# Weighted sums of two key chunks back to back at every second chunk, in a two-layer attention kernel

## What was changed

At an odd step no weighted sums are issued. At an even step from 2 on, behind that step's scores and maxima, the weighted sums of both chunks before are issued, one after the other. Behind the last step, the last two are issued. The order of ScalarE, its waits and the number of buffers stay as they are: the three-deep ring in this source is that of the maxima banks, and the probabilities keep their two buffers.

```diff
                     for m in tiles[1:]:
                         maxima(m)
-                    if step >= 1:
+                    if step >= 2 and step % 2 == 0:
+                        weighted(step - 2)
                         weighted(step - 1)
                     if kc in SHIFT_AT and grp + 1 < GROUPS:
                         shift_rows(2 * (grp + 1) + SHIFT_AT.index(kc))
...
+                weighted(STEPS - 2)
                 weighted(STEPS - 1)
                 to_queries(GROUPS - 1)
                 turn(QT - 1)
```

## The program it belongs to

```python
scores = jnp.einsum('bghnd,bhsd->bghns', q, k)      # B=4, 4 x 4 heads, N=2048, head 16
attn = jax.nn.softmax(scores / SCALE, axis=-1)
out = jnp.einsum('bghns,bhsd->bghnd', attn, v)
out = out.transpose(0, 3, 1, 2, 4).reshape(B, N, NUM_HEADS * HEAD_DIM)
return out @ Wo + bo
```

## Baseline

| | |
|---|---|
| Median of 3 runs | 4180.21 us |
| The profiled execution | 4171.41 us, span 4169.7 us |
| TensorE busy | 3959.6 us, 95% |
| VectorE busy | 3537.5 us, 85% |
| ScalarE busy | 2565.1 us, 62% |
| GpSimd busy | 720.8 us, 17% |
| Chain that ended last | PE 80%, DVE 15%, ACT 2%, POOL 2% |
| Weighted sums (L1261) | 1094.5 us busy, 8192 matmul records |
| Exponentials (L648) | 1984.7 us busy, 2048 instructions |
| Maxima reductions (L924) | 2424.0 us busy, 3904 instructions |

### Profiler output for the unedited kernel

One profiled execution on the slowest core, in us unless ns is written; L12 is line 12 of the kernel. 1 busy time (PEld: TensorE's weight loads), 2 busy tenths in 40 slices (PEclk: granted clock), 3 DMA queues, 4 the chain that ended last, 5 costly groups with the idle time before them and its releaser, 6 DMA issues.

```text
span 4169.7 us, 76467 instructions
## 1 busy us (share of the span) xinstructions
PE 3959.6 (95%) x30854; PEld 1587.1 (38%) x30854; DVE 3537.5 (85%) x6998; ACT 2565.1 (62%) x3330; POOL 720.8 (17%) x1373
## 2 busy tenths in 40 slices
PE   6998999999899899999989989999998998999999
PEld 4663222222566222222256622222226662222222
DVE  5887999996588899999568889999956888999995
ACT  2334777778333477777833347777773335777777
POOL 5451000000354100000045400000004540000000
PEclk9998999999999899999999989999999998999999
DMA  1000000000000000000000000000000000000000
GB/s 49 16 14 16 1 11 1 11 6 1 16 14 14 16 1 11 1 11 6 1 16 15 15 14 1 11 11 1 6 1 16 16 11 13 1 11 11 1 6 6
DMA packets 43408, 42.45 MB, mean 10 GB/s; under 512 B 8112, under 2 KB 42800, under 8 KB 43056
## 3 DMA queue, kind: packets, MB, share of 16 engines
q1 hardware_dynamic: 43056, 37.57, 2.9%
HBM read 20.78 MB, written 16.78 MB: 9 GB/s over the span
## 4 chain that ended last, share of the span: by engine, by line
PE 80%; DVE 15%; ACT 2%; POOL 2%; issue 1%; POOLq 0%; DVEq 0%; ACTq 0%
PE bank L1261 24%; PE bank L1173 15%; PE bank L1248 10%; PE bank L1251 10%; PE bank L1115 3%; DVE am L749 3%; PE bank L1124 3%; DVE mx L924 2%; PE bank L1050 2%; DVE osb L778 2%; ACT am L648 2%; PE bank L1092 1%; PE bank L1306 1%; PE bank L1077 1%; PE bank L1130 1%
## 5 line engine op out<-in xcount | busy, mean ns | idle before, releaser
L924 DVE TENSOR_REDUCE mx<-bank 128x1 f32<-128x512 f32 x3904 | 2424.0, 682 | 59.0 <-PE bank L1173 48.2
L648 ACT ACTIVATE am<-bank 128x1024 f32<-128x1024 f32 x2048 | 1984.7, 1021 | 617.8 <-PE bank L1251 613.0
L1261 PE MATMUL bank<-am,v 128*32 128x512 f32 x8192 | 1094.5, 606 | 2.6 <-ACT am L648 2.6
L1173 PE MATMUL bank<-k,q 64*128 64x512 bf16 x4096 | 811.0, 393 | 106.1 <-DVE mx L924 61.1
L1248 PE MATMUL bank<-q,k 64*128 64x512 bf16 x4096 | 784.4, 380 | 4.7 <-ACT am L648 0.3
L1251 PE MATMUL bank<-q,k 34*128 34x512 bf16 x4096 | 782.9, 379 | 0.0
L1173 PEld LDWEIGHTS bank<-k,q 64*128 64x128 bf16 x4096 | 197.2, 93 | 1234.9 <-DVE mx L924 1123.7
L487 POOL TENSOR_TENSOR qlow<-mmax,minus_one 128x8 bf16<-128x8 f32 x128 | 29.4, 229 | 2541.1 <-DVE mmax L928 2541.1
L1248 PEld LDWEIGHTS bank<-q,k 64*128 64x128 bf16 x4096 | 202.4, 95 | 241.6 <-ACT am L648 93.5
L1251 PEld LDWEIGHTS bank<-q,k 34*128 34x128 bf16 x4096 | 201.2, 95 | 208.2 <-issue 5.3
L1261 PEld LDWEIGHTS bank<-am,v 128*32 128x32 f32 x8192 | 161.4, 108 | 257.2 <-issue 247.6
(11 more groups left out here) (163 smaller groups left out, 3905.3 us busy)
## 6 DMA issues: line engine op xcount, KB each, us to landing
xin<-in_L_attn_x_dram SPq DMA_DIRECT2D x64, 128.0 KB, 2.0
xres_dram<-xn2T SPq DMA_DIRECT2D x64, 128.0 KB, 1.7
yt<-xres_dram SPq DMA_DIRECT2D x16, 512.0 KB, 3.8
out_dram<-yt SPq DMA_DIRECT2D x16, 512.0 KB, 2.9
wqkv<-in_L_attn_W_qkv_dram SPq DMA_DIRECT2D x1, 768.0 KB, 5.1
wu<-in_L_ffn_Wu_dram SPq DMA_DIRECT2D x2, 256.0 KB, 5.0
wve<-in_L_ffn_Wv_dram SPq DMA_DIRECT2D x2, 256.0 KB, 5.5
woe<-in_L_ffn_Wo_dram SPq DMA_DIRECT2D x1, 512.0 KB, 6.0
```

The source lines that it names most:

```text
L648: a.activation(probs[step % PROBS_RING][:, 2 * pair:2 * pair + 2, :], score_banks(entry), ACT.Exp, scale=HD ** -0.5).then_inc(s["s_read"], 1)
L924: v.reduce_max(mx[i][:, side, r, c:c + 1], m_bank(entry), AX_X).then_inc(s["m_read"], 1)
L1173: yield mm(banks_of_sides[side], q1[half, jj, at:at + P], k1[half, jj // 2, c * 512:(c + 1) * 512], start=True, stop=True)
L1261: last = mm(banks[HB * h:HB * (h + 1), O_BANK, :], v1[:, kc, grp % KV, :], probs[step % PROBS_RING][:, h, :], start=kc == 0, stop=kc == KC ...
```

## On the chip

New time over old: 1.1497, so slower.

The changed kernel takes 4802.26 us, the median of 4 runs (4800.66 to 4804.6); the kernel before took 4178.05 us beside it. The ratio is 1.1497, with a 95% interval of 1.1477 to 1.1517. The forecast was 4830 us, between 4640 and 4950.

A forecast was written before the change was run, and what follows sets the result against it. TensorE and VectorE were taken as full before; afterwards a loop through the late exponentials sets about 6.2 us per two steps against 4.98. 1.22 us times 512 is 625 us, plus some 25 us: 4830 us, between 4640 and 4950.

The forecast's parts named there:

- Before, TensorE and VectorE are both full: Attention before the change: TensorE has work almost all of a 2.49 us step, VectorE's four maxima take 2.51 us.
- The pair saves a switch, some 0.2 us per two steps: TensorE: one of two switches between scores' and sums' matmuls goes; VectorE would leave little of the 0.2 us standing.
- The exponentials can't start until the first sums of the pair are done: ScalarE, two probability buffers: exponentials of chunk s wait for the sums of s-2, before done a step earlier.
- Four exponentials in a row, 3.88 us, then the next scores, set the pace: Loop of two steps: exponentials 3.88 us, scores 0.43, maxima 0.3, first sums 0.95, handovers 0.3; 5.9 us against 4.98.
- an addition of 0.3 us: Neighbouring maxima pairs on three banks wait for a reduction and handover: 0.3 us more, so about 6.2 us per two steps.
- strongest way out: Way to be not slower: only the saved switches count, 0.2 us times 512, ending about 4080 us; 2% chance of faster.
- Some 25 us more at the shift transposes: Attention where the shift transposes use the same score banks: some 25 us on top of the loop's 625 us.
- 1.22 us: Predicted growth of two attention steps, from 4.98 to about 6.2 us; times 512 it gives 625 us.

## Afterwards

### Why the forecast of the time was right, and which of its steps was not

**The main cause.** Holding the weighted sums back for a pair starves ScalarE and VectorE, whose small rings of buffers carry them over one chunk's sums and not over two and a delay. It cost 624 us (4802.26 against 4178.05 us). 241 us of it is the wait of the exponentials for one of only two probability buffers: with a third buffer the paired kernel took 4561.21 us. The rest, some 380 us, is the pairing as such: with three buffers and sums just as late but one chunk at a time, it took 4179.05 us, the time before.

**"Before, TensorE and VectorE are both full": right.** A step took 2.49 us of which VectorE's four maxima fill 2.51 by its mean of 0.63 us. With maxima over half of their columns the kernel before fell to 4058.67 us, so VectorE was worth some 120 us there, and any gap cut into VectorE's work had to cost time at once.

**"The pair saves a switch, some 0.2 us per two steps": right in sign, a little too high.** The pair holds TensorE for 1.86 us until the next start, against twice 1.00, which is 0.14 us. No run got the benefit of it: in each one with pairs new waits were larger.

**"The exponentials can't start until the first sums of the pair are done": right.** ScalarE's idle time that the sums end is new, 1181.0 us in 508 waits, and no such wait was left with the third buffer.

**"Four exponentials in a row, 3.88 us, then the next scores, set the pace": wrong in composition.** In the pair read from the trace after the change the four took 3.77 us and ended at 3108.91, and the scores that needed the last one began at 3109.41, some 0.44 us after they could have. What ended last was the maxima path: after the second exponential and the odd chunk's scores, TensorE made maxima, waited 0.78 us for a reduction, and only then went on. The forecast had this as an addition of 0.3 us behind the four exponentials. It runs beside the last two of them and is longer. In only 92 of 504 such places in the trace did the fourth exponential hold the scores up, by 20 us in all. That the sum came so near is luck: it came to 6.2 us and the trace has 6.25 because what it counted in that place, two further exponentials (1.94 us) and 0.3 us for the maxima, was about as long as the way that was taken: 0.44 us for the odd chunk's scores, 1.16 us from maxima to maxima and 0.67 us to the even chunk's second scores, together 2.27 us. With maxima over half of their columns, and nothing else changed, the changed kernel fell by 176 us to 4625.97 us, which a chain of four exponentials alone doesn't allow.

**What the forecast did not see: a third buffer would not have saved it.** It laid the loss on the two probability buffers, and had the maxima as a small addition. With three buffers, two steps still took 5.74 us: eight reductions in 4.88 us and 0.86 us in which VectorE had nothing, because TensorE made no maxima for the 1.86 us of the pair and three banks hold no more than three. The Trainium skill, "Perfetto Trace Analysis", section "Optimization Strategy", says that a gap which returns regularly on an engine that should be full can mean too few buffers in SBUF or PSUM. The trace agrees that the gap returns: the 0.86 us came in each of the two pairs of steps read. No run gave the maxima more banks. The gap also went without one, when the sums came one chunk at a time, as late as before: VectorE then waited 51.2 us for maxima in the whole kernel, against 363.3 us in pairs.

**"In the strongest way out, late exponentials hide behind the pair and it ends at 4080 us; the scores' banks, two pairs, don't allow it": it did not happen.** With two probability buffers the exponentials started 1.13 us into the pair, when its first sums were done, and ran beside the last 0.73 us of it only. With three, the banks were the limit as said: two pairs of score banks let ScalarE take two exponentials during the pair of sums, and then it stands. With a third probability buffer and maxima over half of their columns it idled 1.60 us behind each pair; halving the exponentials there gave 139 us (4401.89 to 4262.44 us). The last 204 us over the 4058.67 us of the kernel before with the same short maxima stayed.

**"Some 25 us more at the shift transposes": right in sign, a little too high.** From one pair's sums to the next the traces of before and after differ by 1.27 us in the two plain intervals in the middle of a group, and by 1.36 and 1.37 us on average in the two with shift transposes: 0.1 us more at 128 places, some 12 us.

**The size.** 1.27 us more per two steps, times 512, would be 650 us, and 624 were measured; the forecast had 1.22 us, and 650 us in all. 1.27 us doesn't hold everywhere: in the interval in which TensorE transposes the sums of the group before, two steps took 5.88 us before and 6.66 after, only 0.78 us more. Over all the intervals between pairs the two traces differ by 613 us.

### What to carry to other kernels

Before putting work of one engine together to save a switch, compare the length of the block with what the rings of the other engines hold: here the block grew from 1.00 to 1.86 us to save 0.14, and three maxima banks and two pairs of score banks were enough for the short one. List every ring that the block feeds or frees, not just the one that the first wait names, and follow each loop to the instruction that ends last. Two producers of one ring that come to stand next to each other lose the cover of what stood between them: a latency of 0.5 us showed up here in full.

### What the runs showed that I had not expected

- Shortening the reductions from 512 to 256 columns took them from 682 to 420 ns, and still TensorE waited 0.52 us between neighbouring maxima. From one to the other it was 0.89 us with the short reductions (3005.90 to 3006.79) and 1.20 us with the long ones (3010.81 to 3012.01 in the kernel with three buffers), so some 0.5 us of either is the matmul and the handovers (0.89 less 0.42, 1.20 less 0.68), which a faster reduction doesn't touch.
- The saving of sums back to back is small beside the matmuls: 16 records took 1.92 us and 8 took 1.06 to 1.07. The Trainium skill, "TensorE: Matmul & The Clock Gate", section "Back-to-back issue gap", gives about 216 ns between isolated matmuls of 512 columns at the full clock, and about 131 ns for each in a sustained stream. The scores, two of 64 or 34 rows side by side, follow each other every 0.22 us, with the granted clock at 1.00 (2.4 GHz) in that stretch: the first figure from pair to pair, and 0.11 us for each matmul. From TensorE's timeline in the kernel with three probability buffers:

```profile
3012.23 0.38 PE L1248 MATMUL bank<-q,k 64*128 64x512 bf16 x2
3012.45 0.38 PE L1251 MATMUL bank<-q,k 34*128 34x512 bf16 x2
3012.67 0.38 PE L1248 MATMUL bank<-q,k 64*128 64x512 bf16 x2
3012.89 0.38 PE L1251 MATMUL bank<-q,k 34*128 34x512 bf16 x2
```

- Sums a whole chunk later, with one more buffer, cost nothing that can be measured (ratio 1.0005).
